# Residual and norms of each attention tile moved into the head loop, small weights and most logits into the last head

### What is the reference?

```python
x = x + _layernorm(_L0_attn_ref(_layernorm(x), Wq, Wk, Wv, Wo, betas))  # 16 heads, 8 segments, a memory per head
x = x + _layernorm(_L0_ffn_ref(_layernorm(x), router_w, ...))           # shared expert + 1 of 8 experts, by row
x = x + _layernorm(_L1_attn_ref(_layernorm(x), Wq, Wk, Wv, Wo))         # linear attention by cumsum
x = x + _layernorm(_L1_ffn_ref(_layernorm(x), weight, scale_weight, bias))

# _L0_ffn_ref, with x the 2048 normed rows of 256:
router_logits = x @ router_w.T                       # 8 logits a row
topk_vals, topk_ids = jax.lax.top_k(router_logits, 1)
xs = x * sigmoid(topk_vals)
routed = sum over e of where(topk_ids == e, (silu(g) * u) @ w_down[e], 0)   # g, u = split(xs @ w_gate_up[e])
return routed + (silu(g) * u) @ shared_down          # g, u = split(x @ shared_gate_up)
```

### What does the change do?

Tile t gets its layernorm statistics in body t + 2 and its residual and second statistics in body t + 3; GpSimd takes both reciprocal roots. The row norms of tiles 0 to 11 run in the last head's body, and so do the loads and turns of the router and of the later block's weights and the logits of six of the eight pairs of tiles. The residual input comes tile by tile in the loop, and its load stands in SyncE's queue with the loads of the head's weights. x1 now lives in Y, the normed rows in `rows`, and the arena is laid out anew so that experts' weights can load as soon as parts of it are free. After the last body the first two row turns of the shared expert stand before the last output projection on TensorE. The rest of the diff renames buffers and semaphores to suit.

```diff
 # SyncE
+            def load_tile(t, par):
+                sp.wait_ge(x1_made, t - 1)
+                sp.dma_start(xh[:, par], x_h[t]).then_inc(xh_loaded[par], 16)
             for h in range(2, H):
                 load_next(h, h % 2)
-            sp.wait_ge(proj_done, H)
-            for t in range(NT):
-                sp.dma_start(x1[:, t], x_h[t]).then_inc(x1_loaded[t // 4], 16)
-            sp.wait_ge(attn_done, 1)
+                if h >= 4:
+                    load_tile(h - 2, h % 2)
+            sp.wait_ge(z_seeded, 2 * H)
 ...
 # GpSimd, at the end of its body
+                rstd_of(n.first - 2, y_var, lnv, lnr, 0, y_rstd, n)
+                rstd_of(n.first - 3, x1_var, lnv, lnr, NT, x1_rstd, n)
 ...
 # VectorE (rows_stats(n) is att_stats(n.first - 2), rows_x1(n) is make_x1(n.first - 3))
+            def att_stats(t):
+                dve.wait_ge(freed[Body.BANK["Wo", 0]], Body(t + 1).turn(("Wo", 0)) + 1)
+                dve.bn_stats(lnst[:, 0], Y[:, t]).then_inc(y_step, 1)
+                dve.wait_ge(y_step, 2 * t + 1)
+                dve.bn_aggr(lnm[:, t], lnst[:, 0]).then_inc(y_step, 1)
+                dve.wait_ge(y_step, 2 * t + 2)
+                dve.tensor_scalar(lnv[:, t:t + 1], lnm[:, t, 1:2], EPS, None, ALU.add).then_inc(y_var, 1)
+            def make_x1(t):
+                dve.wait_ge(y_rstd, t + 1)
+                dve.tensor_scalar(Y[:, t], Y[:, t], lnm[:, t, 0:1], lnr[:, t:t + 1],
+                                  ALU.subtract, ALU.mult).then_inc(x1_step, 1)
+                dve.wait_ge(xh_loaded[t % 2], 16 * (t // 2 + 1))
+                dve.wait_ge(x1_step, 3 * t + 1)
+                dve.tensor_tensor(Y[:, t], Y[:, t], xh[:, t % 2], ALU.add).then_inc(x1_made, 1)
+                dve.wait_ge(x1_made, t + 1)
+                dve.bn_stats(lnst[:, 1], Y[:, t]).then_inc(x1_step, 1)
 ...
+            def norm_x1(t):
+                dve.wait_ge(x1_rstd, t + 1)
+                dve.tensor_scalar(rows[:, t], Y[:, t], lnm[:, NT + t, 0:1], lnr[:, NT + t:NT + t + 1],
+                                  ALU.subtract, ALU.mult).then_inc(xn1_ready, 1)
 ...
             def body(n):
                 deltas(n, 1)
+                norms(n, 0, 1, 2)
 ...
                 combine(n, 1)
+                rows_stats(n)
                 sigmas(n, "q", 2)
                 deltas(n, 4)
+                norms(n, 9, 10, 11)
+                logits_taken(n, 1)
 ...
                 combine(n, 2)
+                rows_x1(n)
                 row_sums(n, 2)
                 deltas(n, 6)
+                logits_taken(n, 3)
 ...
             bodies(body)
-            dve.wait_ge(freed[Body.BANK["Wo", 0]], Body(H - 1).turn(("Wo", 0)) + 1)
-            of_y = [ln_stats(group(Y, g), 4 * g) for g in range(NJ - 1)]
-            for g in range(NJ - 1):
-                make_x1(g)
-                if g:
-                    norm_x1(g - 1)
-            dve.wait_ge(attn_done, 1)
-            of_y.append(ln_stats(group(Y, NJ - 1), 4 * (NJ - 1)))
-            norm_x1(NJ - 2)
-            make_x1(NJ - 1)
-            norm_x1(NJ - 1)
+            make_x1(NT - 3)
+            att_stats(NT - 2)
+            norm_x1(NT - 4)
+            norm_x1(NT - 3)
+            make_x1(NT - 2)
             norm_row(0, 0, 0)
             norm_row(1, 1, 1)
+            norm_x1(NT - 2)
 ...
+            att_stats(NT - 1)
+            make_x1(NT - 1)
+            hidden(0, 0)
+            norm_x1(NT - 1)
+            hidden(1, 1)
 # TensorE
+            def first_rows(n):
+                if n.first != H:
+                    return
+                for r in range(2):
+                    pe.wait_ge(fromm_ready[r], n.count(NSEG - 1))
+                    pe.wait_ge(mem_copied[r], n.count(NSEG - 1))
+                turn_norm(0, 0)
+                turn_rows(mflat[0], NT // 2 - 2).then_inc(pair_turned, 1)
+                turn_norm(1, 1)
             def body(n):
 ...
                 turn_att(n, 3)
+                first_rows(n)
 ...
                 read_memories(n, 2)
+                turn_pair(n, 0)
                 project_out(n)
 ...
                 read_memories(n, 6)
+                turn_pair(n, 4)
+                logits(n, 3)
+                turn_weight(n, 2)
                 turn_probs(n, 1)
 ...
                 read_memories(n, 7)
+                turn_pair(n, 5)
+                logits(n, 4)
+                turn_weight(n, 4)
+                logits(n, 5)
             bodies(body)
```

More of the change, by code:

```diff
@@ L252, in sandwich @@
         z_seeded = sem("z_seeded")
-        attn_done = sem("attn_done")
+        xh_loaded = sems("xh_loaded", 2)
+        y_step = sem("y_step")
+        y_var = sem("y_var")
+        y_rstd = sem("y_rstd")
+        x1_step = sem("x1_step")
+        x1_made = sem("x1_made")
+        x1_var = sem("x1_var")
+        x1_rstd = sem("x1_rstd")
         x_v = dram["L0_attn_x"].rearrange("b (j p) d -> b p j d", p=P)
@@ new lines, in _ @@
+            early = [e for e in range(E) if experts_at + (e + 1) * EXPERT <= early_end]
+            middle = [e for e in range(E) if early_end < experts_at + (e + 1) * EXPERT <= middle_end]
+            for e in early:
+                load_expert(e)
+            load_tile(NT - 2, 0)
+            load_tile(NT - 1, 1)
+            last = Body(H - 1)
+            for r in range(2):
+                sp.wait_ge(read_done[r], last.count(NSEG - 1, NSEG - 1))
+            for name in (("PV", B - 1),):
+                sp.wait_ge(filled[last.BANK[name]], last.turn(name) + 1)
@@ L410, in _ @@
+            for e in middle:
+                load_expert(e)
+            sp.wait_ge(filled[last.BANK["Wo", 0]], Body(H).turn(("Wo", 0)) + 1)
             for e in range(E):
[L411 to L414, removed]
+                if e not in early + middle:
+                    load_expert(e)
@@ L491, in body, with rstd_of @@
                 plus_one(n, "q", 3)
+                rstd_of(n.first - 2, y_var, lnv, lnr, 0, y_rstd, n)
+                rstd_of(n.first - 3, x1_var, lnv, lnr, NT, x1_rstd, n)
+            def rstd_of(t, ready, v, to, base, done, n=None):
+                if t < 0 or (n is not None and n.first >= H):
+                    return
+                pool.wait_ge(ready, t + 1)
+                pool.tensor_tensor(to[:, base + t:base + t + 1], v[:, base + t:base + t + 1], minushalf[:, 0:1],
+                                   ALU.pow).then_inc(done, 1)
             bodies(body)
@@ L542, in gather @@
                 for t in (2 * p, 2 * p + 1):
-                    pool.indirect_dma_start(out=Y[:, t], out_offset=None, in_=ys_d,
+                    pool.indirect_dma_start(out=rows[:, t], out_offset=None, in_=ys_d,
                                             in_offset=bass.IndirectOffsetOnAxis(posi[:, t:t + 1], 0))\
@@ new lines, in norm_x1, with rows_stats, rows_x1, norms @@
+            def norm_x1(t):
+                dve.wait_ge(x1_rstd, t + 1)
+                dve.tensor_scalar(rows[:, t], Y[:, t], lnm[:, NT + t, 0:1], lnr[:, NT + t:NT + t + 1],
+                                  ALU.subtract, ALU.mult).then_inc(xn1_ready, 1)
+            def rows_stats(n):
+                if 2 <= n.first < H:
+                    att_stats(n.first - 2)
+            def rows_x1(n):
+                if 3 <= n.first < H:
+                    make_x1(n.first - 3)
+            def norms(n, *tiles):
+                if n.first == H - 1:
+                    for t in tiles:
+                        norm_x1(t)
@@ new lines, in logits_taken, with scale_weight @@
+            def logits_taken(n, p):
+                name = ("lg", p)
+                if n.makes(name):
+                    k = n.BANK[name]
+                    dve.wait_ge(filled[k], n.turn(name) + 1)
+                    dve.tensor_copy(logit[:, 2 * p:2 * p + 2].rearrange("p t e -> p (t e)"),
+                                    work[k][:, 0:2 * E]).then_inc(freed[k], 1)
+            def scale_weight(n):
+                if n.first == H - 1:
+                    dve.wait_ge(l1_loaded, 16 * 5)
+                    dve.wait_ge(scale_loaded, 16)
+                    for c in range(DC):
+                        dve.tensor_scalar(l1raw[:, 4, c], l1raw[:, 4, c], wscale[:, c:c + 1], None,
+                                          ALU.mult).then_inc(wscaled, 1)
@@ L700, in body @@
                 deltas(n, 2)
+                norms(n, 3, 4, 5)
                 combine(n, 0)
@@ L807, in _ @@
             norm_row(1, 1, 1)
-            dve.wait_ge(post_consts, 9)
+            norm_x1(NT - 2)
+            last = Body(H - 1)
+            name = ("lg", NT // 2 - 3)
+            dve.wait_ge(filled[last.BANK[name]], last.turn(name) + 1)
+            dve.tensor_copy(logit[:, NT - 6:NT - 4].rearrange("p t e -> p (t e)"),
+                            work[last.BANK[name]][:, 0:2 * E]).then_inc(freed[last.BANK[name]], 1)
+            att_stats(NT - 1)
+            make_x1(NT - 1)
             def hidden(n, par):
@@ L825, in wide @@
```

(202 more changed lines are left out.)

344 lines of the change are left out of this document (146 added, 198 removed), and 8 rows, old and new, of the table PRODUCTS.

### What did one profiled run look like?

The page is one execution under the profiler, slowest core; times in us unless marked ns, Lnnn a source line. Parts: engine busy times, 40 slices in busy tenths (PEclk is TensorE's granted clock), DMA queues, the critical chain, the costliest instruction groups (busy, mean ns, idle before and its releaser), DMA issues.

```text
span 1240.4 us, 20405 instructions
## 1 busy us (share of the span) xinstructions
PE 1157.9 (93%) x7316; PEld 868.1 (70%) x7316; DVE 745.4 (60%) x2010; ACT 593.2 (48%) x1480; POOL 227.2 (18%) x247
## 2 busy tenths in 40 slices
PE   5989999999999999999999999975989999997984
PEld 3568778877887778877887788775656666664543
DVE  5676766857667567676685766758521111395787
ACT  4455656657557574565665755742223233231010
POOL 3211111212112111111121211203040001261111
PEclk9999999999999999999999999998799999998997
DMA  8000000000000000000000000024921111121012
GB/s 292 14 1 14 15 1 14 1 14 14 2 14 10 6 14 1 14 14 1 14 1 14 14 1 2 8 62 151 359 80 39 47 46 36 47 81 56 0 35 68
DMA packets 44225, 50.08 MB, mean 40 GB/s; under 512 B 3448, under 2 KB 39936, under 8 KB 44000
## 3 DMA queue, kind: packets, MB, share of 16 engines
q1 hardware_dynamic: 41488, 41.57, 10.2%
q0 software_dynamic: 2640, 7.21, 1.7%
HBM read 36.45 MB, written 12.32 MB: 39 GB/s over the span
## 4 chain that ended last, share of the span: by engine, by line
PE 83%; DVE 11%; issue 2%; POOL 2%; ACT 1%; DMA 1%; POOLq 0%; DVEq 0%; ACTq 0%
PE work L1333 18%; PE work L1581 10%; PE work L1348 9%; PE work L1418 9%; PE readp L1433 8%; PE memp L1455 6%; PE memp L1600 5%; PE work L1396 4%; PE work L1374 3%; PE work L1360 3%; PE work L1406 2%; DVE arena L745 2%; PE memp L1715 1%; PE memp L1592 1%; PE work L1384 1%
## 5 line engine op out<-in xcount | busy, mean ns | idle before, releaser
L480 POOL TENSOR_TENSOR arena<-arena,ones_s 128x512 f32<-128x512 f32 x128 | 136.2, 1069 | 649.3 <-ACT arena L1058 388.0
L1333 PE MATMUL work<-arena,wqkv 128*128 128x512 f32 x512 | 248.3, 609 | 3.6 <-DVE arena L642 2.5
L1079 ACT ACTIVATE arena<-readp,rden 64x128 f32<-64x128 f32 x448 | 138.0, 356 | 59.7 <-DVE rden L622 56.9
L1581 PE MATMUL work<-arena 128*128 (+1 forms) x312 | 142.2, 599 | 0.0
L1333 PEld LDWEIGHTS work<-arena,wqkv 128*128 128x128 f32 x512 | 87.6, 190 | 76.0 <-issue 63.7
L628 DVE SCALAR_TENSOR_TENSOR delta<-readp,rden,arena 64x128 f32<-64x128 f32 x384 | 134.5, 350 | 9.6
L1433 PEld LDWEIGHTS readp<-mem,arena 128*128 128x128 f32 x896 | 113.8, 192 | 33.3 <-issue 30.7
L1348 PE MATMUL work<-wqkv,arena 128*128 128x128 f32 x1024 | 126.6, 277 | 1.8 <-DVE arena L676 1.3
L1348 PEld LDWEIGHTS work<-wqkv,arena 128*128 128x128 f32 x1024 | 119.3, 192 | 3.4 <-DVE arena L676 1.5
L1433 PE MATMUL readp<-mem,arena 128*128 128x129 f32 x896 | 118.9, 275 | 2.9 <-ACT mem L1090 1.4
L813 DVE TENSOR_TENSOR arena<-arena,work 128x512 f32<-128x512 f32 x39 | 26.8, 687 | 156.7 <-ACT arena L1221 156.7
(11 more groups left out here) (167 smaller groups left out, 1661.3 us busy)
## 6 DMA issues: line engine op xcount, KB each, us to landing
arena<-in_L_ffn_w_gate_up_dram SPq DMA_DIRECT2D x8, 1024.0 KB, 14.0
arena<-in_L_ffn_w_down_dram SPq DMA_DIRECT2D x8, 512.0 KB, 12.3
arena<-rows_by_expert SPq DMA_DIRECT2D x23, 128.0 KB, 2.0
outputs_by_expert<-arena POOLq DMA_DIRECT2D x23, 128.0 KB, 2.0
arena<-in_L_attn_x_dram SPq DMA_DIRECT2D x4, 512.0 KB, 5.4
wqkv<-in_L_attn_Wq_dram SPq DMA_DIRECT2D x16, 128.0 KB, 2.3
wqkv<-in_L_attn_Wk_dram SPq DMA_DIRECT2D x16, 128.0 KB, 2.4
wqkv<-in_L_attn_Wv_dram SPq DMA_DIRECT2D x16, 128.0 KB, 2.4
```

What stands on the lines that cost most here:

```text
L480: pool.tensor_tensor(plus1[:, qk], raw[:, qk, g], ones_s[:].to_broadcast([P, S]), ALU.add).then_inc(plus1_done[c], 1)
L1079: ins = act.activation(fromm[o, g % 2, jj + p], readp[r][o, p, 0:DK], ACT.Copy, scale=rden[o, i % 2, b:b + 1])
L1333: ins = pe.matmul(w[:], wqkv[:, m, qk, x], xT[:, x, g], start=(x == 0), stop=(x == DC - 1))
L1581: ins = pe.matmul(work[2 * par + half][:], xj[:, par, c * P:(c + 1) * P], wgu[:, e, c, half * F:(half + 1) * F] if isinstance(e, int) else ...
```

### How long did it take before?

| what | before |
|---|---|
| median of 3 runs | 1244.99 us (1241.89 to 1246.45) |
| the profiled execution, its time and its span | 1242.17 us, 1240.4 us |
| busy, TensorE / VectorE / ScalarE / GpSimd | 1157.9 / 745.4 / 593.2 / 227.2 us |
| TensorE busy in 760 to 820 us (loop) | 58.28 of 60 us, clock 1.00 |
| TensorE busy in 820 to 850 us (last head and output projection) | 22.10 of 30 us, clock 1.00 |
| TensorE busy in 850 to 860 us | 1.39 of 10 us, clock 1.00, then 0.57 |
| TensorE in 875 to 885 us | 9.29 of 10 us, clock 0.50 |
| chain that ended last: PE / DVE / POOL | 83% / 11% / 2% |

### What happened to the run time?

The edit cost 0.57% of the run time.

The changed kernel took 1254.4 us (median of 4 runs, 1249.8 to 1254.9) beside 1245.4 us for the kernel before, a ratio of 1.0057 with a 95% interval of 1.003 to 1.0084. Run again beside the experiments, with 11 runs, it stood at 1.0040 (1.0026 to 1.0054). It is slower, by about half a per cent. The profiled execution is the fastest of the four: the other three took 1254.4 to 1254.9 us, with a mean granted clock of 0.973 to 0.974 where it has 0.977.

The account below looks back on a forecast made before the run. TensorE was taken to bound the head loop, and a chain of combine, norms, logits, routing and scatter the stretch up to the experts. 1245 - 9 + 5 = 1241 us, said as 1239 for partly hidden loop loss; range 1225 to 1254.

Parts of the forecast that it names:

- chain of norms of 31 us: VectorE's norms between last combine and logits: nearly all 31 us leave the chain, only tile 15 and parts of 13, 14 stay.
- The loop: make_x1 on VectorE ahead of the seventh segment's deltas: 1.8 us against 1.5 slack, 0.4 us lost per head, 5 in all.
- The last head: Added transposes and small matmuls on TensorE, about 15 us, half falling into gaps, so the last head grows by about 8.
- The wait in front of the projection: TensorE waits 6 or 7 us before the output projection for norm rows of tiles 0 and 1, behind tiles 13 and 14.
- Tile 15's logits behind the projection: Tile 15's norms, logits and routing follow the projection; sorted rows start near 886 to 888, a gain of 8 to 10 us.
- the 2 us taken off: From the summed 1241 us to the forecast 1239, since part of the loop's loss may be hidden.
- The expert stages: Stages after the sorted rows: they keep the gain of 8 to 10 us.
- a way to the other side: Strongest slower case, 1254 us: loop loses 1.2 us a head and the clock falls; slower overall had chance 0.25.
- weight loads waiting behind the residual's: First half of the 1254 us case: in the loop the weight load also waits behind x1, costing 1.2 us a head.
- the projection's wait brings it down: Second half of the 1254 us case: TensorE's wait before the output projection lowers its clock; no separate size given.

### Why was the prediction wrong?

**The main cause.** The change was forecast to bring the time from 1245 to 1239 us and it took 1254.4. It moved a chain of norms of 31 us off the path, and the stretch from the last combine to the sorted rows did become 12.4 us shorter. But the last head became 12.3 us longer, which cancels that, and the loop became 6.4 us longer, which nothing pays for. What decides the sign are two places in the order of work. The residual step stands on VectorE in front of deltas that the memory update waits for: with it at the end of the body the ratio to the kernel before fell from 1.0040 to 1.0009. The first rows' turns stand on TensorE in front of the last output projection and wait 4.6 us for VectorE: with them behind it the ratio was 1.0001. With both moved the same change is faster than the kernel before, at 0.9970 (0.9958 to 0.9981).

**The loop: right in mechanism, a little small.** The prediction set 1.8 us of added VectorE work against 1.5 us of slack and expected 0.4 us in each of 13 heads, 5 us. Measured were 6.4 us: a head takes 50.94 us instead of 50.40, and 50.39 with the step at the end of VectorE's body. Moving the step took 4.9 of the 6.4 us away; the rest is a wait that the moved step makes itself, in front of the last head's first memory read.

**The last head: the step that failed.** The prediction took about 15 us of added TensorE work, let half of it fall into gaps and came to 8 us. Measured were 12.3. The work was sized about right: pair turns, weight turns and logits were busy for 4.2, 3.3 and 6.1 us. The gaps did not take it: TensorE was idle for 7.2 us of this stretch before the change and for 8.1 us after it, and busy for 11.4 us more. The step looked at TensorE alone; but each turn also needs a copy on ScalarE and a PSUM bank until that copy is done. ScalarE copies the memory as well, and its copies run in program order, so each added copy of 0.6 us that stands ahead delays the next read. Leaving out three quarters of the weights' turns but none of the copies shortened the head by 0.4 us; leaving out turns and copies shortened it by 5.7, by estimate about 1.3 of it through a granted clock that stayed at 1.00 where it had fallen to 0.66. The Trainium skill (TensorE: Matmul & The Clock Gate, section Architectural detail: the array is 16× 32×32, not 1× 128×128) says that ScalarE and VectorE take their instructions strictly first in, first out. The trace agrees: the memory update ended at 852.0 us, and the memory copy started at 853.8, behind the reads of the memory and two more copies that had nothing to do with it. For the pairs and logits, the larger part of the added work, the split was not tried.

**The wait in front of the projection: right.** TensorE was forecast to wait 6 or 7 us for the norm rows of two tiles before the last output projection. From the last combine to the projection it became 8.1 us instead of 2.1, 6.1 more, and taking the wait away brought the sorted rows 4.6 us earlier.

**Tile 15's logits behind the projection: a second step that failed.** The prediction let tile 15's norms, its logits and the routing follow the projection and put the sorted rows near 886 to 888 us. They came at 902.1, 15.1 us after the middle of that. The loop's 6.4 us were counted apart, and 4.3 are what the last head took beyond the 8. The 4.4 that remain lie between the projection's end and the last logits, which took 11.2 us: the routing from these logits on took 14.9 us, not more than the 15.7 of the kernel before, though it waits 4.5 us for the ranks in it, since the kernel before waits 6.7 there. In the 11.2 us the shared expert's products of tiles 0 and 1 stand on TensorE ahead of the last turn, which the prediction put at nothing. Tile 15's row waited 1.4 us on VectorE behind the gating of tile 0, which waits for the first product, and its turn then 2.5 us on TensorE behind the second. That is read from the trace and was not tried.

**The rest.** The sum of the prediction gave 1241; the 2 us taken off because part of the loop's loss might be hidden had no row behind them, and that loss came out larger than forecast. The expert stages were to keep the gain, and they took 1.3 us longer. The range ended at 1254, with a way to the other side that comes near the measured time, but not by its mechanism: of its two halves, weight loads waiting behind the residual's did not happen, for the trace has no such wait, and the clock did fall, but that the projection's wait brings it down is not shown: over the projection it was 0.93 and 0.77 in two profiles with that wait, and 0.70 in the kernel with both moves, which does not have it, where the kernel before had 1.00.

### What carries over to other kernels?

Work moved off the end of a chain has to be priced in its new place on every engine that it touches: a TensorE gap is of use only if the copy that follows, and the PSUM bank it holds, have a gap too. When in-order work is inserted, put it behind the last operation that something waits for in that stretch and not merely where an engine has idle time in the sum. And when a gain cancels, look for the stretch that became longer by as much: here three time marks (first read of the last head, last combine, sorted rows) split a difference of 7.6 us into +6.4, +12.3, -12.4 and +1.3.

### What was not expected of the hardware?

Products with only 8 output columns cost at least 70% of the time of full turns with 128. From 812 to 862 us of the changed kernel, the groups by line (count, busy us, mean ns, idle before) of pair turns, with 128 columns out, and of logits, with 8:

```profile
L1629 PE MATMUL work<-arena 128*128 128x8 f32 x48 | 6.1, 253 | 0.0
L1622 PE MATMUL work<-ident,arena 128*128 128x128 f32 x24 | 4.2, 302 | 0.2 <-ACT arena L1227 0.2
```

48 logit products took 6.1 us, 127 ns apiece, although each writes only 8 columns; the 24 turns, with 16 times as many columns out, took 4.2 us, 175 ns apiece. In 812 to 855 us, where the granted clock was 1.00, it was 123 and 156 ns. Both forms load 128 columns of weights, and TensorE's weight loads for the logits were busy for the same 6.1 us. The Trainium skill (TensorE: Matmul & The Clock Gate, LDWEIGHTS) puts a weight load at its columns divided by 1.2, in ns, which would be 107 ns for 128 columns, an estimate from that page. The 123 ns at full clock are 15% above it; the trace's records of single loads are longer, 192 ns there, and overlap.
